# Matmuls of a constant matrix in four waits of TensorE

**Profiler page.** One profiled execution on the slowest core, in us unless ns is written; L12 is line 12 of the kernel. 1 busy time (PEld: TensorE's weight loads), 2 busy tenths in 40 slices (PEclk: granted clock), 3 DMA queues, 4 the chain that ended last, 5 costly groups with the idle time before them and its releaser, 6 DMA issues.

```text
span 856.2 us, 17119 instructions
## 1 busy us (share of the span) xinstructions
PE 800.5 (93%) x6549; PEld 397.5 (46%) x6550; DVE 607.3 (71%) x1194; ACT 298.4 (35%) x408; POOL 353.4 (41%) x367
## 2 busy tenths in 40 slices
PE   6889969868988997999999999999999999999898
PEld 2445444433644443544544554454454455445443
DVE  4523664587797677548786886887788687688896
ACT  5833743533602112421351242134135223231710
POOL 2532461232006350463283357428427534751053
PEclk9999979968999999999999999999999999999999
DMA  9330115000000333397288649819846962984676
GB/s 335 133 150 4 41 38 175 1 2 0 2 2 0 110 100 133 119 351 278 77 289 306 221 145 357 297 39 343 296 158 233 344 240 98 362 283 153 240 241 194
DMA packets 56216, 147.45 MB, mean 172 GB/s; under 512 B 7680, under 2 KB 10816, under 8 KB 54112
## 3 DMA queue, kind: packets, MB, share of 16 engines
q1 hardware_dynamic: 43040, 108.91, 35.5%
q0 software_dynamic: 12544, 36.71, 13.0%
q10 hardware_dynamic: 576, 1.05, 0.4%
HBM read 93.40 MB, written 53.25 MB: 171 GB/s over the span
## 4 chain that ended last, share of the span: by engine, by line
PE 81%; DVE 11%; DMA 3%; issue 3%; ACT 1%; SPq 0%; ACTq 0%; DVEq 0%
PE bank L1566 57%; PE bank L1878 9%; PE bank L1892 5%; DVE r_w L1395 2%; DMA outs_dram<-r_mid 2%; PE bank L1859 2%; PE bank L1843 2%; PE bank L1608 1%; DMA r_v<-qk_t 1%; PE bank L1654 1%; PE bank L1638 1%; PE bank L1672 1%; PE bank L1828 1%; PE bank L1717 1%; ACT r_mid L959 1%
## 5 line engine op out<-in xcount | busy, mean ns | idle before, releaser
L1566 PE MATMUL bank<-r_split,xt_split 128*128 128x512 f16 x1536 | 344.0, 380 | 0.0
L1566 PEld LDWEIGHTS bank<-r_split,xt_split 128*128 128x128 f16 x1536 | 149.8, 98 | 168.5 <-issue 1.4
L717 POOL DMA_INDIRECT rows_dram<-r_w,r_pt x112 | 141.0, 1259 | 145.5 <-ACT r_w L945 111.9
L1395 DVE SCALAR_TENSOR_TENSOR r_w<-bank,gate_h,r_w 128x128 f32<-128x128 f32 x448 | 156.8, 350 | 48.9 <-PE bank L1566 35.2
L730 POOL DMA_INDIRECT r_qk<-outs_dram,r_pt x112 | 113.2, 1010 | 93.7 <-DVE r_pt L1439 46.9
L1878 PE MATMUL bank<-r_w,r_mid 128*128 x483 | 107.2, 379 | 4.0 <-ACT r_w L959 2.3
L1566 PE MATMUL bank<-xt_split,r_v 128*128 128x512 f16 x384 | 84.6, 379 | 2.1 <-DVE r_w L1395 1.2
L1878 PEld LDWEIGHTS bank<-r_w,r_mid 128*128 128x128 f16 x483 | 47.2, 98 | 60.2 <-issue 9.0
L1566 PE MATMUL bank<-r_w,xt_split 128*128 128x512 f16 (+1 forms) x288 | 56.0, 354 | 4.5 <-issue 3.5
L1566 PEld LDWEIGHTS bank<-xt_split,r_v 128*128 128x128 f16 x384 | 37.0, 98 | 48.3 <-ACT r_mid L959 3.1
L926 ACT ACTIVATE r_w<-r_stage 128x2048 f16<-128x2048 f32 x14 | 26.0, 1902 | 82.5 <-DMA r_stage<-o_w 82.5
(11 more groups left out here) (213 smaller groups left out, 969.6 us busy)
## 6 DMA issues: line engine op xcount, KB each, us to landing
outs_dram<-r_w SPq DMA_DIRECT2D x42, 512.0 KB, 4.2
outs_dram<-r_mid SPq DMA_DIRECT2D x35, 512.0 KB, 4.2
r_stage<-v_w SPq DMA_DIRECT2D x8, 2048.0 KB
r_stage<-o_w SPq DMA_DIRECT2D x8, 2048.0 KB
r_v<-qk_t SPq DMA_DIRECT2D x8, 512.0 KB, 9.3
r_v<-gate_dram SPq DMA_DIRECT2D x8, 512.0 KB, 6.8
xres<-x SPq DMA_DIRECT2D x2, 1024.0 KB, 12.3
out<-xres SPq DMA_DIRECT2D x8, 256.0 KB, 3.4
```

The source lines that it names most:

```text
L717: pool.indirect_dma_start(rows_dram, bass.IndirectOffsetOnAxis(ap=pos_now[:, n:n + 1], axis=0), ctx_rows[:, t, :], None).then_inc(rows_sca ...
L1395: ins = dve.scalar_tensor_tensor(out=v, in0=part, scalar=scale, in1=v, op0=ALU.mult, op1=ALU.add)
L1566: last = pe.matmul(bank[:, 0:width], stat(a, k), mov(b, k), start=(k == 0 and (a, b) == (0, 0)), stop=(k == KD - 1 and a == 1))
```

**Old kernel.**

| what | us |
|---|---|
| median of 3 runs | 858.17 (856.62 to 860.32) |
| the profiled execution, its own time | 857.92 |
| its span in the trace | 856.2 |
| TensorE busy (matmul) | 800.5 (93%) |
| VectorE busy | 607.3 (71%) |
| ScalarE busy | 298.4 (35%) |
| GpSimd busy | 353.4 (41%) |

**Reference program.**

```python
x = x + xattn(layernorm(x), ctx, ctx, Wq, bq, Wk, bk, Wv, bv, Wo, bo)   # causal, 16 heads
# second layer, on layernorm(x); h = 16 heads, d = 32
w = (x @ Wqkv.T).reshape(b, n, h, d).transpose(0, 2, 1, 3)
w_normed = w / max(sqrt(sum(w * w, axis=-2)), 1e-12)
logits = sum(w_normed * w_normed, axis=-1) * temp
Pi = softmax(logits, axis=1)                                   # over the heads
Pi_norm = Pi / (sum(Pi, axis=-1) + 1e-8)
dots = einsum("bhn,bhnd->bhd", Pi_norm, w * w)
out = -(w * Pi[..., None]) / (1 + dots)[:, :, None, :]
x = x + out.transpose(0, 2, 1, 3).reshape(b, n, dim) @ Wout.T + bout
x = x + switch_head_ffn(layernorm(x), q_w, k_w, v_w, o_w, sel_v_w, sel_o_w, route_scale)
```

**Change tried.** Four words fl are put into the list, which TensorE alone knows. At such a word it multiplies a 128x128 float16 matrix of ones, which the kernel has for another purpose, by itself four times side by side (128x512), 14, 10, 12 or 10 times, into the bank that the next wide product will write. It waits for that bank as the next product would; nothing reads the result, and no semaphore is raised. fl3 (10 matmuls) stands on TensorE between at13 and x103, fl0 (14) between pb03 and lg1, fl1 (10) between lg1 and pt1, fl2 (12) between wout03 and wout10.

```diff
-vl2 tp13 lx10 rs10 at13 n103 n100 b103 ah11 ah13 al11 ah10 b100 al13 x103 ah12 al10 x100 n101 hz al12 xh100 x101
+vl2 tp13 lx10 rs10 at13 n103 n100 b103 ah11 ah13 al11 ah10 b100 al13 fl3 x103 ah12 al10 x100 n101 hz al12 xh100
...
-inv1 pk03 pw03 pr03 lg1 pr02 co0 lm1 z01 z00 le1 me1 zh00 z03 zh01 zl00 pt1 z02 pc1 zl01 zh02 pl1 zh03 zl02 pb10
+inv1 pk03 pw03 pr03 fl0 lg1 pr02 co0 lm1 z01 z00 le1 me1 zh00 z03 zh01 zl00 fl1 pt1 z02 pc1 zl01 zh02 pl1 zh03
...
-st202 zl12 res103 zl13 st203 wout10 var20 lx20 rs20 wout11 res110 n200 st210 n201 x200 res111 x201 n203 st211
+zh13 zl11 st202 zl12 res103 zl13 st203 fl2 wout10 var20 lx20 rs20 wout11 res110 n200 st210 n201 x200 res111 x201
...
+FILL = (14, 10, 12, 10)
...
+            def fill(n):
+
+                g = next(ACC_AT[e] for x in FRONT[FRONT.index(("fl", n)):] for e in acc_entries(x))
+                if g >= ACC:
+                    pe.wait_ge(*freed(_ACC[g - ACC], "acc"))
+                for _ in range(FILL[n]):
+                    pe.matmul(accb(g)[:, :], ones_low[:, :], ones_low[:, :].unsqueeze(1).broadcast_to([P, D // P, P]),
+                              start=True, stop=True)
...
-                  "rk": rank_pairs, "qk": lambda m: head_qk(0, m), "xv": lambda c, t: head_values(0, c * NT + t),
+                  "rk": rank_pairs, "fl": fill, "qk": lambda m: head_qk(0, m), "xv": lambda c, t: head_values(0, c * NT + t),
```

More of the change, by code:

```diff
@@ L66 @@
 st101 sr12 wo02 sm13 vs1 ss13 at10 sn12 res002 se13 st102 vl1 sr13 wo03 tp12 at11 res003 sn13 st103 var10 at12
-vl2 tp13 lx10 rs10 at13 n103 n100 b103 ah11 ah13 al11 ah10 b100 al13 x103 ah12 al10 x100 n101 hz al12 xh100 x101
-b101 hi8 xl100 wo10 n102 sc8 b102 xh101 xh103 xl101 x102 lo8 xl103 wo11 xh102 res010 xl102 st110 w00 res011
+vl2 tp13 lx10 rs10 at13 n103 n100 b103 ah11 ah13 al11 ah10 b100 al13 fl3 x103 ah12 al10 x100 n101 hz al12 xh100
+x101 b101 hi8 xl100 wo10 n102 sc8 b102 xh101 xh103 xl101 x102 lo8 xl103 wo11 xh102 res010 xl102 st110 w00 res011
 st111 wo12 ws00 wc00 ns00 w01 res012 st112 wo13 ws01 wc01 ns01 w02 res013 st113 var11 lx11 w03 ws02 rs11 wc02
@@ L72 @@
 pq00 pk00 pr00 pw00 pb01 ws12 w13 pq01 wc12 ns12 pk01 pr01 pw01 pb02 ws13 pb03 pq02 wc13 ns13 pk02 pq03 pw02
-inv1 pk03 pw03 pr03 lg1 pr02 co0 lm1 z01 z00 le1 me1 zh00 z03 zh01 zl00 pt1 z02 pc1 zl01 zh02 pl1 zh03 zl02 pb10
-pu1 pb11 pq10 ps1 zl03 pk10 pb12 pse1 wout00 pw10 pq11 pr10 pk11 pq12 pw11 pr11 pb13 pk12 wout01 pr12 pw12 pq13
-res100 pk13 pr13 pw13 st200 wout02 co1 res101 z11 z10 z13 wout03 st201 zh10 z12 zh11 zl10 zh12 res102 zh13 zl11
-st202 zl12 res103 zl13 st203 wout10 var20 lx20 rs20 wout11 res110 n200 st210 n201 x200 res111 x201 n203 st211
[L77 to L81, removed]
+inv1 pk03 pw03 pr03 fl0 lg1 pr02 co0 lm1 z01 z00 le1 me1 zh00 z03 zh01 zl00 fl1 pt1 z02 pc1 zl01 zh02 pl1 zh03
+zl02 pb10 pu1 pb11 pq10 ps1 zl03 pk10 pb12 pse1 wout00 pw10 pq11 pr10 pk11 pq12 pw11 pr11 pb13 pk12 wout01 pr12
+pw12 pq13 res100 pk13 pr13 pw13 st200 wout02 co1 res101 z11 z10 z13 wout03 st201 zh10 z12 zh11 zl10 zh12 res102
+zh13 zl11 st202 zl12 res103 zl13 st203 fl2 wout10 var20 lx20 rs20 wout11 res110 n200 st210 n201 x200 res111 x201
+n203 st211 wout12 xh201 n202 xl201 xh200 xl200 x203 res112 x202 xh203 st212 wout13 xh202 xl203 xl202 gl0 res113
+st213 var21 lx21 qk0 sg0 rs21 qk2 n212 rt00 eqk0 n213 x212 xv00 eqk2 n211 xh212 rt01 x213 x211 xh213 xv02 n210
+xh211 x210 xl212 xv01 xh210 xl213 xl210 xl211 rt02 sl0 gl1 gz0 tv00 sg1 tv02 qk1 tv01 xv03 rt10 eqk1 xv10 tv03
+xv12 tv10 rt11 xv04 xv06 tv12 qk3 rt12 sl1 rk cr pn xv13 gz1 eqk3 nt tv04 wh0 tv06 xv07 tv13 wl0 xv05 tv07 xv11
+wh1 tv05 wl1 xv14 tv11 hs tv14 xv15 hm he hr hn xv16 tv15 ht xv17 tv16 hc0 wh2 tv17 hc1 wl2
 """
```

**Predicted.** From about 120 to 220 us, short TensorE products alternating with dependent VectorE steps, and clock falls after waits, not DMA or arithmetic volume. Savings of 1.6, 1.0 and 2.0 us sum to 4.6: 853.6 us, range 849.5 to 858.0.

**Effect.** The kernel now needs 0.5% less time.

The median falls from 857.87 us (six runs of the kernel before, 856.62 to 860.32) to 853.93 us (six runs, 851.72 to 854.91). The ratio is 0.995, with an interval of 0.9934 to 0.9966: faster by half a per cent. The profiled execution of the changed kernel took 854.91 us, its span in the trace is 853.2 us.

What follows compares the result with a forecast made beforehand.

Steps and rivals of the forecast that it cites:

- at full clock a fill fits its wait and delays nothing: Fills of 14, 10 and 12 take about 3.0, 2.2, 2.6 us in waits of 3.91, 3.03, 3.14: no delay.
- The last fill: Ahead of wout10: the two products behind the wait take about 5.4 us at full clock, not 7.03; 1.6 us back.
- The first fill: Ahead of the transposes: up to 3.8 us in a 2.70 us wait, 1.1 delay, clock some 3 earlier; 1.0 net.
- its two windows at the lower clock: Two stretches around the four waits where the granted clock is 0.50, with TensorE called idle or nearly so.
- The middle pair: Fills ahead of lg1 and pt1: could save 3.4 us, counted as 2.0, since VectorE is busy and idle stretches remain.
- the saving of 3.4 us: Middle pair's possible saving: 1.4 us in the small products after 186 us, the rest in the product of 4.60.
- the prediction's reason, idle time: After the middle fills some 1.5 us idle stretches remain, so the clock may fall anyway; 2.0 us counted, not 3.4.
- an earlier start shifts the later work whole: VectorE carries the chain from 226 to 264 us, and an earlier start shifts it whole; no separate size given.

**Why the prediction was right in its total and wrong in one term.**

The main cause of the gain is TensorE's clock. Before the change the first two products of the second layer's output projection for the second half (wout10 and wout11) ran partly at the lower level, 1.2 GHz, behind a wait of TensorE of 3.14 us (granted clock 0.50 from 208 to 210 us); with twelve matmuls of a constant in this wait the clock stays at 2.4 GHz (1.00 in all windows from 200 to 210 us) and the pair takes 5.34 us in place of 7.03. This fill alone shortened the stretch by 1.7 us; with one matmul in place of twelve the same pair took 7.03 us. That step, the largest, is shown by both runs; the other 2.2 us of the gain are taken apart below, and not all of it is placed.

Forecast were 853.6 us and 4.6 us of gain; measured were 853.93 us and a ratio of 0.995 (0.9934 to 0.9966), 3.9 us by the medians. The steps one by one:

- That at full clock a fill fits its wait and delays nothing held for the middle and the last: fourteen matmuls took 3.19 us and ten 2.33, so four more cost 0.86 us or 0.215 each, and lg1 (the logits of the second half) and wout10 still waited 0.78 and 0.55 us. The Trainium skill, on its page "TensorE: Matmul & The Clock Gate", section "Wait — 56ns, not 53.3ns?", gives 215.7 ns from start to start for 512 columns at the upper level; these traces agree.
- The last fill, ahead of wout10: forecast 1.6 us, measured 1.7.
- The first fill, between the last context products and the transposes of the next layer: forecast 1.1 us of delay, the clock back about 3 us earlier, 1.0 net. The transposes started 4.71 us behind the start of the last context products in place of 3.54, so 1.2 us of delay. The clock came back earlier than forecast, by about 5.6 us in the two profiled executions (granted clock 0.96 from 127 to 128 us; before, 0.67 from 132 to 133), and the stretch was 1.4 us shorter there; by the means of eight executions it is 1.0 us shorter (9.3 us with the fill, 10.2 without). The prediction called TensorE idle or nearly so in its two windows at the lower clock; in the first, 122 to 124 us, it was busy for 0.85 of 2.00 us.
- The middle pair, the fills ahead of lg1 and of pt1 (the transpose of Pi for the second half), is the term that was mis-sized: "I count 2.0 us", where 0.6 us came in the two profiled executions and 0.3 by the means of seven. The clock was up at lg1 and pt1 now, but VectorE sets their times, as the prediction said: counted from the four products ahead of them that spread Pi, lg1 started after 4.94 us in place of 4.95, and pt1 after 9.87 as before. Behind the idle 1.42 and 1.76 us that were left, the clock fell to 0.50, and wout00, the next wide product, took 4.41 us in place of the 2.76 that the saving of 3.4 us rested on (its share there was 2.0 us, where 4.60 less 2.76 is 1.8). The prediction named this way and still gave it more than half of the saving. With these two stretches filled as well, the small products ahead of wout00 took 2.65 us in place of 3.88 and the kernel 850.62 us, a ratio of 0.991 (0.9886 to 0.9933) to the kernel before; wout00 took 4.45 us even then, so the prediction's reason, idle time, was only part of it.
- That an earlier start shifts the later work whole held up to the products that number the rows of each expert, 3.65 us ahead at 260.8 us. There the clock fell in a wait of 2.69 us on VectorE in the profiled execution of the change, and 1.4 us went back; before the change the same wait had passed without a fall. The prediction had no term for that. Whether the fall is a price of the change stays open: 45.2 us for this stretch stands in two traces, of the kernel before and of the last fill alone, and 46.6 to 46.9 in five, all of kernels with the first fill or the middle pair; the instructions in it are the same in all.

The three stages with fills sum to 3.0 us of gain, where 4.6 were forecast and 3.9 measured: that the total came so near the forecast is in part luck, as it stands nearer than its terms do. The totals with the last fill alone, the first alone and the middle pair alone fell by 3.1, 0.7 and 2.6 us against the kernel before, run beside them (854.58, 857.06 and 855.15 us against 857.71). That is 6.4 us together, more than the 3.9 us of the whole change; the intervals are 2 to 3 us wide, that of the whole change as well. A part of such differences lies outside the fills: up to the last context products, ahead of every fill, all these kernels run the same code, and these products started between 119.96 and 122.76 us in the eight traces. In the trace with the last fill alone this made up 2.8 us of the 5.0 by which its span was shorter. How much of the medians it makes stays open, since each kernel has one trace.

On the clock itself, the Trainium skill says on its page "TensorE: Matmul & The Clock Gate", section "What's actually happening", that "the default state is throttled, and activity releases the throttle", and that the point of release varies from run to run. The traces agree in the main: 0.50 stands behind waits and 1.00 within long runs of products, with the exception told at the end, and the stretch of the first fill took 9.93 to 10.79 us in the three kernels without it, though their code is the same there.

TensorE's busy time rose from 800.5 to 808.6 us while the kernel became faster, and 12.4 us of it are fills. The Trainium skill, on its page "Trainium Kernel Development and Optimization", section "Performance Expectations", calls matmul busy time "a bad metric for how close a kernel is to roofline".

**What to carry to other kernels.**

Where TensorE waits a few microseconds and the granted clock falls into the next big product, matmuls that nobody reads, sized to end before the wait does, can give back the product's loss (here 1.7 us for 2.75 us of fill in a wait of 3.14); look for it in the granted clock by window, not in the busy share. Place the fill at the wait itself and not at the next word of the program: one placed ahead of work that doesn't wait put 2.0 of its 2.4 us on the path, and the kernel took 856.93 us in place of 853.93. And count a saving only for work that stands behind no further wait: the pair of fills with idle stretches behind it gave a sixth of the 2.0 us that was put down for it.

**What the runs showed of the hardware that was not expected.**

The clock fell although TensorE was nearly always busy: with the middle filled further it was busy 1.77 of 2.00 us from 182 us on and 2.00 of 2.00 from 184 us on, up to 184.56 us with products of 16 rows or 16 columns and then with a wide product, and the granted clock went to 0.50 at about 185.4 us. And like waits ended differently: in or behind the 2.7 us between the two products that number the experts' rows the clock stayed at 1.00 in two traces, and fell in five. Single executions differ, too, where the code is the same: the first 120 us differed by 2.8 us between two traces, nearly as much as the 3.0 us of the three stages with fills.
